# Loading the projection weights in two channel halves and re-ordering the first scalings of a transformer block

## What was changed

The projection weights `wqkv` are loaded by two transfers of 128 channels each, with a semaphore each, and the projection of batch 0 waits half by half. The load of x for batches 2 and 3 is issued after those of the identity and of the second scale matrix (`tw2`), where it was ahead of both. On VectorE the gain of the first norm and the scaling of batch 0, now in two halves, are put among the last two steps of the angle table; batch 1 is scaled on GpSimd. ScalarE's first two sines wait for one step less of the table. The reduction that makes `pick` moves from before the first rotation to behind the second. The later sums of squares (`first_squares(2)`, `first_squares(3)`) and the second scales write 16 columns for each result where they wrote 64 or 128; only the first 8 columns or fewer of each are read.

```diff
@@ -137,7 +137,7 @@
         v_bank = bank("v_bank")
 
         ld_small, ld_pos, ld_tw1, ld_tw2 = sem("ld_small"), sem("ld_pos"), sem("ld_tw1"), sem("ld_tw2")
-        ld_wqkv, ld_ident = sem("ld_wqkv"), sem("ld_ident")
+        ld_wqkv, ld_ident = [sem(f"ld_wqkv{k}") for k in range(KT)], sem("ld_ident")
         ld_x = [sem(f"ld_x{i}") for i in range(PAIRS + 1)]
         ld_w = [sem(f"ld_w{i}") for i in range(CHUNKS)]
         topz_ready, topb_ready, pick_ready, tophi_ready, topcut_ready = sem("topz_ready"), sem("topb_ready"), sem("pick_ready"), sem("tophi_ready"), sem("topcut_ready")
@@ -147,7 +147,7 @@
         tab_step, table_ready, trig_ready = sem("tab_step"), sem("table_ready"), sem("trig_ready")
         sq_ready, sqsum_ready, ss_done, ln1_ready, rstd1_ready = sem("sq_ready"), sem("sqsum_ready"), sem("ss_done"), sem("ln1_ready"), sem("rstd1_ready")
         turn_ready = sem("turn_ready")
-        norm_ready, norm_late_ready = sem("norm_ready"), sem("norm_late_ready")
+        norm0_ready, norm1_ready, norm_late_ready = sem("norm0_ready"), sem("norm1_ready"), sem("norm_late_ready")
         qkv_done, sin_ready, cos_ready = sem("qkv_done"), sem("sin_ready"), sem("cos_ready")
         v_ready, turned_ready = sem("v_ready"), sem("turned_ready")
         turn_done, qk_ready = sem("turn_done"), sem("qk_ready")
@@ -214,10 +214,11 @@
             load_x(0, toks(0))
             sp.dma_start(tw1_s[:, :, :], tw1.rearrange("(k p) n -> p k n", p=P)).then_inc(ld_tw1, 16)
             load_x(1, toks(1))
-            sp.dma_start(wqkv_s[:, :, :], wqkv.rearrange("(k p) n -> p k n", p=P)).then_inc(ld_wqkv, 16)
-            load_x(2, toks(2, 2))
+            for k in range(KT):
+                sp.dma_start(wqkv_s[:, k, :], wqkv[k * P:(k + 1) * P, :]).then_inc(ld_wqkv[k], 16)
             sp.dma_start(ident[:, :], consts[:, C_IDENT:C_IDENT + P]).then_inc(ld_ident, 16)
             sp.dma_start(tw2_s[:, :, :], tw2.rearrange("(k p) n -> p k n", p=P)).then_inc(ld_tw2, 16)
+            load_x(2, toks(2, 2))
             load_x(3, toks(4, 2))
             load_x(4, toks(6, 2))
             for n in list(range(1, 4)) + [0] + list(range(4, CHUNKS)):
@@ -246,12 +247,12 @@
                 for _ in range(n):
                     pe.matmul(r_banks[:, 3, 0:P], ones[:, :], ones[:, :], start=True, stop=True)
 
-            def scales(tw, ld, dst, done, ms=range(KT)):
+            def scales(tw, ld, dst, done, w):
                 pe.wait_ge(ld, 16)
-                for m in ms:
+                for m in range(KT):
                     for k in range(KT):
-                        mm = pe.matmul(dst[:, m * S:(m + 1) * S], tw[:, k, m * P:(m + 1) * P],
-                                       small[:, C_COND + k * B:C_COND + (k + 1) * B].unsqueeze(1).to_broadcast([P, S // B, B]),
+                        mm = pe.matmul(dst[:, m * S:m * S + w], tw[:, k, m * P:(m + 1) * P],
+                                       small[:, C_COND + k * B:C_COND + (k + 1) * B].unsqueeze(1).to_broadcast([P, w // B, B]),
                                        start=k == 0, stop=k == KT - 1)
                 mm.then_inc(done, 1)
 
@@ -263,14 +264,15 @@
                         pe.wait_ge(sqsum_ready, b // 2)
                     ks = range(KT) if n < 2 else range(1)
                     for k in ks:
-                        mm = pe.matmul(ss1_cols(n)[:, i, :], square[:, k, toks(b)], ones[:, 0:S // 2 if n == 2 else S],
+                        w = S if n < 2 else S // 8
+                        mm = pe.matmul(ss1_cols(n)[:, i, 0:w], square[:, k, toks(b)], ones[:, 0:w],
                                        start=k == 0, stop=k == ks[-1])
                 mm.then_inc(ss_done, 1)
 
             def project(b, ks=range(KT)):
-                if b < 2:
-                    pe.wait_ge(norm_ready, b + 1)
-                elif b < 4:
+                if b == 1:
+                    pe.wait_ge(norm1_ready, 1)
+                elif 2 <= b < 4:
                     pe.wait_ge(norm_late_ready, b // 2)
                 if b >= 2:
                     last = b - 1 if b > 4 else b - 2
@@ -285,6 +287,9 @@
                     mm.then_inc(qkv_done, 1)
                     return
                 for k in ks:
+                    if b == 0:
+                        pe.wait_ge(ld_wqkv[k], 16)
+                        pe.wait_ge(norm0_ready, k + 1)
                     mm = pe.matmul(qkv_bank(b)[:, 0:QKV], norm[:, k, toks(b)], wqkv_s[:, k, :], start=k == 0, stop=k == KT - 1)
                     if k == KT - 1:
                         mm.then_inc(qkv_done, 1)
@@ -439,13 +444,12 @@
             warm_up(WARM_UPS[0])
             first_squares(0)
             pe.wait_ge(ld_small, 16)
-            scales(tw1_s, ld_tw1, v_bank, scale1_done)
+            scales(tw1_s, ld_tw1, v_bank, scale1_done, S)
             first_squares(1)
-            pe.wait_ge(ld_wqkv, 16)
             project(0)
             project(1)
             pe.wait_ge(gain1_ready, KT)
-            scales(tw2_s, ld_tw2, v_bank, scale2_done)
+            scales(tw2_s, ld_tw2, v_bank, scale2_done, S // 8)
             pe.wait_ge(ld_ident, 16)
             turn_qk(0)
             project(2, (0,))
@@ -556,7 +560,8 @@
                 copy(w_h[:, n, :], w_s[:, n, :]).then_inc(wh_ready, 1)
 
             def cut_wqkv():
-                act_e.wait_ge(ld_wqkv, 16)
+                for k in range(KT):
+                    act_e.wait_ge(ld_wqkv[k], 16)
                 copy(wqkv_h, wqkv_s[:, :, :]).then_inc(wqkvh_ready, 1)
 
             def cut_wo():
@@ -611,9 +616,10 @@
             root1(0)
             square_x(1)
             nc.scalar.preload_act_table_set(SIN_TABLE)
-            act_e.wait_ge(tab_step, TAB_STEPS)
+            act_e.wait_ge(tab_step, TAB_STEPS - 1)
             nc.scalar.activation(trig[:, :, 0, :], wrap[:, 0, :, :], ACT.Sin, scale=-1.0).then_inc(trig_ready, 1)
             nc.scalar.activation(trig[:, :, 1, :], wrap[:, 0, :, :], ACT.Sin).then_inc(trig_ready, 1)
+            act_e.wait_ge(tab_step, TAB_STEPS)
             nc.scalar.activation(trig[:, :, 2, :], wrap[:, 1, :, :], ACT.Sin, scale=-1.0, bias=half_pi[:, 0:1]).then_inc(trig_ready, 1)
             nc.scalar.preload_act_table_set(EXP_TABLE)
             root1(1)
@@ -689,11 +695,11 @@
                     ve.tensor_scalar(dst[:, k, :], src[:, k * S:k * S + B], 1.0, small[:, c_ln + k:c_ln + k + 1],
                                      ALU.add, ALU.mult).then_inc(ready, 1)
 
-            def scale_x(b):
-                dve.wait_ge(ld_x[b], 16)
-                dve.wait_ge(gain1_ready, KT)
-                ve.tensor_tensor(norm[:, :, toks(b)], x[:, :, toks(b)], gain1[:, :, b:b + 1].to_broadcast([P, KT, S]),
-                                 ALU.mult).then_inc(norm_ready, 1)
+            def scale_x0(k):
+                dve.wait_ge(ld_x[0], 16)
+                dve.wait_ge(gain1_ready, k + 1)
+                ve.tensor_tensor(norm[:, k, toks(0)], x[:, k, toks(0)], gain1[:, k, 0:1].to_broadcast([P, S]),
+                                 ALU.mult).then_inc(norm0_ready, 1)
 
             def scale_turn(n):
                 r = slice(ss1_batches[n][0], ss1_batches[n][-1] + 1)
@@ -814,20 +820,20 @@
             take_turns(COARSE)
             count_turns(1.0 / TWO_PI)
             take_turns(1.0)
+            gain(v_bank, C_LN1, gain1, scale1_done, 1, gain1_ready)
+            scale_x0(0)
             ve.tensor_scalar(wrap[:, 0, :, :], angle[:, :, :], PI_LOW, -PI_LOW, ALU.min, ALU.max).then_inc(tab_step, 1)
+            scale_x0(1)
             ve.scalar_tensor_tensor(out=wrap[:, 1, :, :], in0=angle[:, :, :], scalar=-1.0, in1=angle[:, :, :],
                                     op0=ALU.mult, op1=ALU.max).then_inc(tab_step, 1)
             assert table[0] + 2 == TAB_STEPS
-            gain(v_bank, C_LN1, gain1, scale1_done, 1, gain1_ready)
-            scale_x(0)
-            scale_x(1)
             scale_turn(0)
+            rotate(0)
+            scale_turn(1)
+            rotate(1)
             dve.wait_ge(ld_ident, 16)
             ve.tensor_reduce(pick[:, :], ident[:, :].rearrange("p (j q g) -> p g j q", j=RG, g=KT)[:, :, :, 0:2],
                              AX.XY, ALU.max).then_inc(pick_ready, 1)
-            rotate(0)
-            scale_turn(1)
-            rotate(1)
             gain(v_bank, C_LN2, gain2, scale2_done, 1, gain2_ready)
             maxima(0)
             scale_turn(2)
@@ -948,7 +954,9 @@
                 r = toks(2 * p, 2)
                 gp.tensor_tensor(square[:, 0, r], square[:, 0, r], square[:, 1, r], ALU.add).then_inc(sqsum_ready, 1)
 
+            pool.wait_ge(ld_x[1], 16)
             pool.wait_ge(gain1_ready, KT)
+            gp.tensor_tensor(norm[:, :, toks(1)], x[:, :, toks(1)], gain1[:, :, 1:2].to_broadcast([P, KT, S]), ALU.mult).then_inc(norm1_ready, 1)
             scale_x(1)
             pool.wait_ge(turn_ready, 2)
             add_squares(1)
```

## The program it belongs to

```python
def ada_rms(x, t, w, tw):
    n = x * jax.lax.rsqrt(jnp.mean(jnp.square(x), axis=-1, keepdims=True) + EPS)
    scale = t @ tw.T
    return n * (w * (1.0 + scale))[:, None, :]

h = ada_rms(x, time_emb, ln1_w, ln1_tw)
q, k, v = (h @ Wq.T), (h @ Wk.T), (h @ Wv.T)     # reshaped to heads
q, k = apply_rope(q, pos_ids), apply_rope(k, pos_ids)
attn = softmax(q @ k.T / sqrt(HD))
x = x + (attn @ v) @ Wo.T
h = ada_rms(x, time_emb, ln2_w, ln2_tw)
return x + (silu(h @ Wg.T) * (h @ Wu.T)) @ Wd.T
```

## Baseline

| what | value |
|---|---|
| device time, median of 3 runs | 122.08 us (121.72 to 122.42) |
| the profiled execution's own time | 121.9 us |
| its span in the profile | 120.1 us |
| granted TensorE clock | 1.0 of full speed |
| busy: TensorE, VectorE, ScalarE, GpSimd | 96%, 63%, 49%, 41% |
| transfers in the first slices of 3 us | 64, 235, 287, 380, 393, 384 GB/s |

### One profiled run, no edit

One profiled execution on the slowest core, in us unless ns is written; L12 is line 12 of the kernel. 1 busy time (PEld: TensorE's weight loads), 2 busy tenths in 40 slices (PEclk: granted clock), 3 DMA queues, 4 the chain that ended last, 5 costly groups with the idle time before them and its releaser, 6 DMA issues.

```text
span 120.1 us, 2246 instructions
## 1 busy us (share of the span) xinstructions
PE 114.8 (96%) x830; PEld 89.9 (75%) x830; DVE 76.1 (63%) x158; ACT 58.6 (49%) x114; POOL 48.8 (41%) x69
## 2 busy tenths in 40 slices
PE   6979999999999999999999999999999999999990
PEld 6957686777778655788888888888888888888880
DVE  1869976878975739399920794866476265246381
ACT  4497585887777878994041468742101101110100
POOL 1016768796676881999999900000000000000000
PEclk9999999999999999999999999999999999999999
DMA  2899991000000000000000000000004000000004
GB/s 64 235 287 380 393 384 64 0 5 0 3 5 0 5 0 3 0 0 5 0 0 0 0 0 0 0 0 0 5 0 175 0 0 0 3 0 0 0 5 175
DMA packets 5211, 6.59 MB, mean 55 GB/s; under 512 B 720, under 2 KB 3152, under 8 KB 5200
## 3 DMA queue, kind: packets, MB, share of 16 engines
q1 hardware_dynamic: 5056, 6.44, 15.9%
q10 hardware_dynamic: 144, 0.00, 0.1%
HBM read 5.40 MB, written 1.05 MB: 54 GB/s over the span
## 4 chain that ended last, share of the span: by engine, by line
PE 87%; DMA 4%; issue 2%; ACT 1%; SPq 1%; DVE 1%; POOL 0%
PE r_banks L235 12%; PE r_banks L234 12%; PE r_banks L236 12%; PE x_bank L234 7%; PE x_bank L235 7%; PE x_bank L236 7%; PE r_banks L316 4%; PE x_bank L288 4%; DMA wqkv_s<-in_wqkv 4%; PE x_bank L357 3%; PE y_bank L299 2%; PE r_banks L331 2%; PE v_bank L357 2%; PE y_bank L323 1%; DVE top L745 1%
## 5 line engine op out<-in xcount | busy, mean ns | idle before, releaser
L781 DVE TENSOR_TENSOR act<-r_banks,gate 128x512 f32<-128x512 f32 x16 | 11.0, 689 | 25.0 <-PE r_banks L236 22.1
L598 ACT ACTIVATE gate<-r_banks 128x512 f32<-128x512 f32 x16 | 9.3, 595 | 29.9 <-PE r_banks L236 27.1
L235 PE MATMUL r_banks<-h_l,w_h 128*128 128x512 f32 x60 | 23.8, 397 | 0.0
L234 PE MATMUL r_banks<-h_h,w_h 128*128 128x512 f32 x60 | 23.7, 396 | 0.0
L236 PE MATMUL r_banks<-h_h,w_l 128*128 128x512 f32 x60 | 23.6, 393 | 0.0
L897 POOL TENSOR_TENSOR w_l<-w_s,w_h 128x512 fp32r<-128x512 f32 x12 | 16.5, 1399 | 2.6 <-DVE h_l L772 2.6
L785 DVE TENSOR_TENSOR act_l<-act,act_h 128x512 fp32r<-128x512 f32 x16 | 13.5, 841 | 0.5
L236 PEld LDWEIGHTS r_banks<-h_h,w_l 128*128 128x128 f32 x60 | 11.3, 188 | 2.8
L234 PEld LDWEIGHTS r_banks<-h_h,w_h 128*128 128x128 f32 x60 | 11.3, 188 | 2.8
L235 PEld LDWEIGHTS r_banks<-h_l,w_h 128*128 128x128 f32 x60 | 11.3, 188 | 2.6
L745 DVE TENSOR_REDUCE top<-r_banks 128x4 f32<-128x512 f32 (+1 forms) x15 | 10.2, 720 | 2.3 <-issue 1.5
(11 more groups left out here) (162 smaller groups left out, 217.6 us busy)
## 6 DMA issues: line engine op xcount, KB each, us to landing
w_s<-in_weights SPq DMA_DIRECT2D x13, 256.0 KB, 6.2
x<-in_x_t SPq DMA_DIRECT2D x3, 256.0 KB, 5.3
out_t<-x SPq DMA_DIRECT2D x3, 256.0 KB, 2.1
tw_s<-in_tw SPq DMA_DIRECT2D x2, 256.0 KB, 4.0
wqkv_s<-in_wqkv SPq DMA_DIRECT2D x1, 320.0 KB, 4.8
x<-in_x_t SPq DMA_DIRECT2D x2, 128.0 KB, 2.7
out_t<-x SPq DMA_DIRECT2D x2, 128.0 KB, 2.0
ident<-in_consts SPq DMA_DIRECT2D x1, 64.0 KB, 4.9
```

The source lines that it names most:

```text
L234: pe.matmul(dst, wh, xh, start=first, stop=False)
L235: pe.matmul(dst, wh, xl, start=False, stop=False)
L598: nc.scalar.activation(gate[:, n % 2, :], r_banks[:, n % 2, :], ACT.Silu).then_inc(g_free, 1)
L781: ve.tensor_tensor(act[:, n % 2, :], r_banks[:, 2 + n % 2, :], gate[:, n % 2, :], ALU.mult).then_inc(u_free, 1)
```

## Forecast, written ahead of the run

The projection weights' load was taken to bound the kernel where the change acts; 0.6 us from its halves and some tenths from narrower passes, not all passed on, gave 122.08 - 0.55 = 121.5 us, between 120.9 and 122.4.

## Measured

The kernel now needs 0.5% less time.

The changed kernel took 121.74 us (median of 20 runs, 120.98 to 122.56) against 122.27 us for the kernel before in the same comparison (20 runs, 121.7 to 123.64): ratio 0.995, 95% interval 0.9933 to 0.9967. Two later comparisons of the same kernel gave 0.9964 (0.9941 to 0.9986) and 0.9924 (0.9893 to 0.9954).

A forecast was written before the change was run, and what follows sets the result against it.

The forecast's parts named there:

- The projection weights bound the kernel where the change acts: Ahead of the projections of batches 0 and 1: the chain runs from the weights' load, ending at 7.42 us, into eight matmul passes.
- an earlier first half: At the projection: the first 160 KB arrive some 0.6 us earlier, so batches 0 and 1 end about 0.6 us sooner.
- the strongest way to a slower end: At GpSimd: x of batches 2 and 3 comes over 1.1 us later, costing the loop 0.6 us: 122.7 us; slower: 0.16.
- The rotation starts near 8.4 us, since the sines stay where they are: At the first rotation: ScalarE's sines stay in place and the pick moves away, so it starts 0.45 us earlier than 8.85 us.
- The transpose near 14.1 us: At the first maxima's transpose, 14.68 us before: held by TensorE's queue, which loses 0.6 us by the load and some tenths more.
- Some tenths from the narrower passes: In TensorE's queue ahead of the first transpose: narrower sums and scales take some tenths of a us off.
- those inside the loop would give nothing: In the loop: the narrowed sums were hidden by the maxima and give nothing.
- The loop hands the shift on: Behind the first transpose: the loop, and the MLP behind it, pass on the earlier transpose; 0.55 us in the sum.

## Review

### Why the prediction was right in size and sign, and where its path was wrong

The prediction was 0.55 us faster (121.5 us), with the whole of it won at the start, ahead of the first rotation, and visible at the transpose of the first maxima. The kernel became 0.53 us faster (122.27 to 121.74 us, ratio 0.995, interval 0.9933 to 0.9967). The sign and the size were right, but that the size came out is luck: 0.34 us of it came from a stall that the prediction does not mention, which leaves about 0.2 us for the start.

1. **The main cause that the traces show was not in the prediction: a stall of VectorE, worth 0.34 us, that the change removes by chance.** In the kernel before VectorE stood idle for 1.15 us ahead of the maxima of the third batch, 0.4 us longer than its wait for the scores lasted ("issue"). The change makes VectorE's program one wait instruction longer ahead of that point: the source has as many waits as before, but the first gain now stands behind two of them, the last table step's and its own. With nothing but one such wait, met at once, added to the kernel before, the idle stretch fell to 0.74 us and the time to 0.9947 of before (0.992 to 0.9973). With one wait taken out of the changed kernel the stretch was back at 1.16 us. In eleven traces it is 1.15 to 1.16 us in the five where the reduction is VectorE's 64th instruction on record, and 0.74 to 0.76 us in the six where it is the 65th. From the first transpose to the first Silu of the MLP the five took 35.56 to 35.59 us and the six 35.23 to 35.26 us. A border in the instruction stream fits: the reduction itself is unchanged (1.29 us for the two halves in both), and only its place in the program counts. That the instruction fetch is behind it was argued, not shown. The Trainium skill, page "Runtime: NRT & Kernel Launch", section "Instruction fetch mechanics", says that instructions come in blocks of 256 and that crossing a border is "mostly hidden". The 64th instruction on record is no such border by that count, and the 0.4 us at it is not hidden, so the page does not settle what the traces show here.

2. **"The projection weights bound the kernel where the change acts": right, but by less than was priced, and not by the halves.** The prediction took 0.6 us for an earlier first half, with the whole load on time as before. But in the trace that it rests on, the scaled x of batch 0 was ready only at 7.34 us, 0.08 us ahead of the load at 7.42 us; with the load in halves alone, the projection started at 7.34 us instead of 7.48. With the halves joined into one load again, the changed kernel kept its gain (0.9958, 0.9933 to 0.9984). A single load landed at 6.88 us or sooner in the two traces where x of batches 2 and 3 is loaded later, and at 7.3 to 7.9 us in the three where it is not; that move alone was not run. The prediction took that move for a risk only, the strongest way to a slower end. That end did not come: GpSimd's scaling of that x started at 8.86 to 9.89 us instead of 8.26 to 8.80, and nothing behind it waited long enough to show in the time. The halves alone gave 0.9961 (0.9932 to 0.999); the new order at the start (gain and scaling among the last table steps, batch 1 on GpSimd, the pick and x of batches 2 and 3 later) without halves and with the stall gave 0.9953 (0.9917 to 0.9989).

3. **"The rotation starts near 8.4 us, since the sines stay where they are": this step failed.** They do not stay. The last table steps, from which the sines are made, stand behind the gain and the first scaling now, and the first of them runs beside GpSimd's scaling of batch 1: 0.67 us instead of 0.23. The rotation started at 8.58 to 9.56 us in the seven traces with the new order, against 8.72 to 9.47 us in the four with the old. In all seven it starts 2.57 to 2.59 us behind the end of TensorE's first scales, and these ended anywhere from 5.88 to 6.99 us in the eleven executions; in the old order the sines did not depend on them. With early scales (5.99 us) the new order had the rotation at 8.58 us, 0.27 us ahead of the trace of before. The Trainium skill, page "SBUF — State Buffer", section "Who interferes with whom", says of GpSimd and a VectorE instruction in one of its two-port modes that whichever issues first gets the shared ports "for the whole instruction" while the other blocks. The traces agree: GpSimd's scaling ran from 6.89 to 7.50 us, and the VectorE step that began at 6.92 us ended at 7.59 us. The mode of that step is not in the trace.

4. **"The transpose near 14.1 us": not seen.** It came at 14.42 to 15.35 us with the new order and at 14.56 to 15.30 us with the old. The trace that the prediction rested on (14.68 us, 121.9 us) was a quick execution of a kernel whose median is 122.3 us; in two others with the same start the transpose came at 15.12 and 15.30 us.

5. **"Some tenths from the narrower passes": this term was mis-sized.** Eight passes of 16 columns took 0.96 us and eight of 128 took 1.05 us, 0.09 us for an eighth of the columns. From the rotation to the first transpose five of the six traces with narrow passes took 5.79 us and the five with wide ones 5.83 to 5.84 us. Alone the narrow passes gave 1.002 (0.9994 to 1.0046). That those inside the loop would give nothing was right.

6. **"The loop hands the shift on": right.** Of the 0.4 us at the third maxima 0.34 us reached the MLP, and behind the first Silu all eleven traces take the same time to VectorE's last step, 67.03 to 67.05 us.

**What stays open.** One wait more alone, the load halves alone and the new order alone measure 0.4 to 0.5%, all together 0.4 to 0.8%, which looks as if they did not add. With the stall taken at its 0.34 us (0.28%) from the traces they can: an estimate of 0.22 to 0.29 us for the start beside it lies within the intervals of all three comparisons of the whole change, of the changed kernel with the stall put back (0.9961, 0.9939 to 0.9983) and of the others that have the new order. But no trace shows that gain of the start: the rotation begins at 9.08 us in the mean of the traces with the new order and at 9.09 us with the old. Which part of the new order carries it (the earlier gain, batch 1 on GpSimd, the later pick, the later load of x) was not separated. Nor is it known what sets the time at which TensorE's passes get fast, which the new order pays for and the old does not.

### What to carry to other kernels

Look for idle stretches that the profile puts down to "issue" ahead of an instruction on the critical path: here one instruction more or less in front of one took away or gave back 0.4 us, and a neutral edit that only shifts the program is the control to run beside any small gain. When a load is on the path, look first at what is issued right behind it and runs beside it; an order that moves 256 KB back gave as much as splitting the load. Then look how close behind the load the next wait stands: here it was 0.08 us, where 0.6 us had been counted on. Before counting on an engine's slack, check what else it is made to wait for: an angle table that hangs on nothing is worth keeping ahead of a gain that hangs on another engine's pace.

### What the runs showed of the hardware that was not expected

- VectorE lost 0.41 us at a fixed place of its program (1.15 us idle against 0.74), in five traces of five, whatever the time at which it came there (18.64 to 19.35 us start of the instruction ahead): its 64th instruction on record began 0.45 to 0.46 us after the wait ahead of it was over. With one wait instruction more ahead, the same reduction began 0.04 to 0.05 us after the wait, in six traces of six.
- A VectorE step that takes 0.21 to 0.23 us alone took 0.67 and 0.94 us beside one GpSimd instruction, and ended 0.07 to 0.09 us after it.
- A 320 KB load took 3.9 and 4.2 us from issue to landing with 64 KB issued right behind it, and 4.6, 4.8 and 5.2 us with 256 KB.
- TensorE's passes of 128 columns started 0.11 us or 0.21 us apart at the same point of the same program and at a granted clock of 1.0, from execution to execution; the change from the one to the other came anywhere between the first squares of batch 0 and the passes behind the first scales.
